# A Perceiver layer with a mixture of experts: the wait for the last adding scatter, on GpSimd or on SyncE

## The chip, the core and the metric

One core of a Trainium2 chip runs the whole layer as one program. The metric is device time in microseconds (us): the median of several executions. A profile shows one execution, as a span from the first to the last instruction.

## What is computed

```python
x = x + xattn(layernorm(x), ctx, ctx, mask, ...)   # 16 heads, 16 batches, 64 queries against 512 keys
x = x + attn(layernorm(x), Wq1, Wk1, Wk2, Wproj)   # running sums along the sequence
x = x + ffn(layernorm(x), router, gating, up, down)

def ffn(x):                                        # 8 experts, the best 2 of each of 1024 tokens
    probs = softmax(x @ router)
    weights, indices = top_k(probs, 2)
    full = sum over the 2 picks of one_hot(indices) * softmax(weights)
    h = silu(x @ gating[e]) * (x @ up[e])
    return sum over e of (h @ down[e]) * full[:, e]
```

## The kernel before

The program runs in three stages, one for each line of the reference. Each product of 32-bit numbers is made as three products of rounded parts (lines 1302 to 1304). This case is about the last stage and about how the program ends.

**The last stage.** Routing sorts the 2 x 1024 picks into tiles of 128 rows, each tile for one expert; how many tiles there are is known on the chip alone (`used_tiles`, from 16 to 23; the data here give 19). Before that, SyncE has written the residual rows to `out` (`residual_row`, line 362, semaphore `rows_kept`), so that each tile's result only has to be added to it. For each tile GpSimd gathers the rows of the tokens (`tokens`, line 513) and the weights of the picks (`share_slots`, line 520); TensorE, ScalarE and VectorE make the expert's products; VectorE scales the result into `y_sb` (line 1254, semaphore `y_out`); and GpSimd adds it to `out` with an indirect DMA that adds (`result`, line 528). That DMA is called the adding scatter here. Two tiles can add to the same row, so each scatter waits until the one before has landed (`y_stored`, line 527). The weights of the experts are loaded by SyncE, in a loop over the experts (lines 379 to 382) that is ahead of the products.

**The order on GpSimd.** The first 16 tiles are written out (`tile`, line 541). From there on the list goes by nested branches (`tiles_from`, lines 563 to 571): if the number of tiles is t, `tail` for the last tile, and if it is more, one more tile and so on. `tail` issues the last scatter, whose landing raises a semaphore of its own, `last_landed`, by 16, and waits for the last gathers, which were issued for a tile that never comes (line 556). Behind the branches stands one line:

```python
            tiles_from(full)
            pool.wait_ge(last_landed, 16)
```

**The end of the program.** All five engines work inside one block. Where the block ends, each engine runs a DRAIN, and then a barrier follows: each engine reports to GpSimd, GpSimd releases all, and the program is over. No source line stands for these instructions; the profile puts them on line 55. SyncE's own list ends with the loop over the experts.

Of the kernel before, what the change touches and what calls it, by code (L numbers as in the profile page):

```python
# [48 lines left out]
def program(nc, x, ctxT, mask, wq, bq, wk, wv, bv, wf, bf, wq1, bq1, wk1, bk1, wk2, bk2, wproj, bproj, router,  # L49
# [5 lines left out]
    with ExitStack() as stack:  # L55
        def sem(name):
            return stack.enter_context(nc.semaphore(name))
# [170 lines left out]
        share_in, last_landed = [sem(f"share_in{n}") for n in range(2)], sem("last_landed")  # L228
# [76 lines left out]
        @block.sync  # L305
        def _(sp):
            x_tiles = x.rearrange("(i p) d -> p i d", p=P)
            sp.dma_start(resid[:, 0:2, :], x_tiles[:, 0:2, :]).then_inc(x_in[0], 16)
            sp.dma_start(resid[:, 2:4, :], x_tiles[:, 2:4, :]).then_inc(x_in[1], 16)
            sp.dma_start(wq_raw, wq.rearrange("p (c n) -> p c n", c=2)).then_inc(wq_in, 16)  # L310
            sp.dma_start(resid[:, 4:8, :], x_tiles[:, 4:8, :]).then_inc(x_in[2], 16)
            sp.dma_start(wk_raw, wk.rearrange("p (c n) -> p c n", c=2)).then_inc(wk_in, 16)
            sp.dma_start(wv_raw, wv.rearrange("p (c n) -> p c n", c=C)).then_inc(wv_in, 16)
            sp.dma_start(bq_col[:, :], bq).then_inc(cols_in, 16)
            sp.dma_start(bv_col[:, :], bv).then_inc(cols_in, 16)
            sp.dma_start(bf_row, bf.partition_broadcast(P)).then_inc(cols_in, 16)
            sp.dma_start(router_sb[:, :, :], router).then_inc(cols_in, 16)
            sp.dma_start(bk1_col[:, :], bk1).then_inc(cols_in, 16)
            sp.dma_start(bq1_col[:, :], bq1).then_inc(cols_in, 16)
            sp.dma_start(bk2_col[:, :], bk2).then_inc(cols_in, 16)  # L320
            sp.dma_start(wf_raw, wf.rearrange("p (c n) -> p c n", c=C)).then_inc(wf_in, 16)

            def load(b, first=False):

                if first:
                    sp.wait_ge(w_lo, 2)
                else:
                    sp.wait_ge(ctx_lo_done, b * 2)
                sp.dma_start(ctx_raw[:, :, :], ctxT[b].rearrange("p (c n) -> p c n", c=C)).then_inc(ctx_in, 16)
                if not first:  # L330
                    sp.wait_ge(mask_done, b)
                for half in range(2):
                    sp.dma_start(mask_raw[64 * half:64 * half + 64, :], mask[b]).then_inc(mask_in, 16)

            load(0, first=True)
            with sp.Fori(1, B) as b:
                load(b)

            weights = [wk1, wq1, wk2, wproj]
            sp.wait_ge(kv_mm, B * 8)  # L340
            for n in range(4):
                if n >= 2:
                    sp.wait_ge(l2_lo, n - 1)
                sp.dma_start(l2_raw[n % 2][:, :, :], weights[n].rearrange("p (c n) -> p c n", c=C)).then_inc(l2_in[n], 16)
                if n == 1:
                    sp.wait_ge(o_done, NT)
                    sp.dma_start(bproj_row[:, :], bproj.partition_broadcast(P)).then_inc(bproj_in, 16)


            def piece(e, n):  # L350
                at = e if isinstance(e, int) else bass.ds(e, 1)
                src = (gate_up if n < 2 else down)[at, n % 2]
                sp.dma_start(w_raw[n].rearrange("p a c n -> p (a c n)") if n < 2 else w_raw[n].rearrange("p c n -> p (c n)"),
                             src if isinstance(e, int) else src.rearrange("a p n -> (a p) n")).then_inc(piece_in[n], 16)

            def normed_row(i):
                sp.wait_ge(xn3_kept, i + 1)
                sp.dma_start(normed_rows[P * i:P * i + P, :], xn3[:, i, :]).then_inc(xn3_stored, 16)

            def residual_row(i):  # L360
                sp.wait_ge(l2_done, i + 1)
                sp.dma_start(out[P * i:P * i + P, :], resid[:, i, :]).then_inc(rows_kept, 16)

            sp.wait_ge(l2_lo, 3)
            sp.wait_ge(wp_split, 1)
            piece(0, 0)
            sp.wait_ge(l2_mm, 6 * STEPS)
            piece(0, 1)
            for i in range(NT - 2):
                normed_row(i)  # L370
                residual_row(i)
            sp.wait_ge(o_lo_done, 2 * STEPS)
            for n in (2, 3):
                piece(0, n)
            for i in range(NT - 2, NT):
                normed_row(i)
            for i in range(NT - 2, NT):
                residual_row(i)
            with sp.Fori(1, EXPERTS) as e:
                for n in range(4):  # L380
                    sp.wait_ge(piece_lo[n], e * PIECE_PARTS[n])
                    piece(e, n)

        @block.gpsimd
        def _(pool):
# [177 lines left out]
            def tiles_from(t):  # L563
                if t == SLOT_TILES:
                    tail(t - 1)
                    return
                with pool.If(tiles == t):
                    tail(t - 1)
                with pool.If(tiles > t):
                    tile(t)  # L570
                    tiles_from(t + 1)

            tiles_from(full)
            pool.wait_ge(last_landed, 16)

        @block.scalar
        def _(act):
# [1099 lines left out]
```

## Time and profile before

| | |
|---|---|
| runs | 1148.2 us median of 3 (1146.28, 1148.2, 1150.23) |
| the profiled execution | 1151.95 us, its span 1150.2 us |
| TensorE busy | 1099.7 us, 96% of the span |
| VectorE / ScalarE / GpSimd busy | 889.8 / 590.2 / 214.9 us |
| mean granted TensorE clock | 0.98 of full speed |
| DMA | 96.73 MB, 84 GB/s over the span |

Busy time counts an engine's own work: waiting, branches, DRAIN and semaphores aren't in it. They show in the rows of the sequencers, whose names end in q (POOLq is GpSimd's, SPq SyncE's). A DMA that GpSimd issues has a row of its own for the time in which GpSimd writes it, and its landing is told apart from that row.

### The profile page before, as it was taken

Reading aid. Unit: us, or ns where it says so; the run is one execution under the profiler, and the core shown is the slowest. Engines: PE = TensorE matmul, PEld = TensorE weight load, DVE = VectorE, ACT = ScalarE, POOL = GpSimd, SP = SyncE. Lnnn points to the kernel's source line nnn. Section 1 sums busy time; section 2 is a strip of 40 time slices with the busy share of each in tenths; the row PEclk is TensorE's granted clock in tenths of the full one; section 3 lists DMA queues with packets and bytes.
Section 4 is the critical chain, followed back from the end, with each engine's and each line's share of the span. In section 5 each row is a group of like instructions: output and inputs, shape, how many; then the busy total and the mean of one; then the engine's idle time right before and its main releaser. Section 6 shows DMA issues by size and latency. Waiting matters only on the chain.

```text
span 1150.2 us, 18952 instructions
## 1 busy us (share of the span) xinstructions
PE 1099.7 (96%) x5862; PEld 938.8 (82%) x5863; DVE 889.8 (77%) x1703; ACT 590.2 (51%) x1092; POOL 214.9 (19%) x200
## 2 busy tenths in 40 slices
PE   5999999999999999999989899988999999999995
PEld 4788888888888888888868889978788888888884
DVE  6599899998989989899887998968367666466461
ACT  3677667677766667666644322232154534344330
POOL 2411100111101111001103223122123233132231
PEclk9999999999999999999998979988999999999998
DMA  6211011110111110111012200073355656366211
GB/s 229 92 47 38 10 46 46 46 46 3 43 46 46 46 45 2 44 46 46 1 68 89 74 1 0 1 292 136 126 187 171 230 179 211 96 216 203 70 32 17
DMA packets 20245, 96.73 MB, mean 84 GB/s; under 512 B 4256, under 2 KB 4272, under 8 KB 13040
## 3 DMA queue, kind: packets, MB, share of 16 engines
q1 hardware_dynamic: 15152, 86.54, 21.0%
q0 software_dynamic: 5056, 9.72, 4.4%
q8 instruction: 20, 0.33, 0.1%
q14 instruction: 17, 0.14, 0.0%
HBM read 87.85 MB, written 9.18 MB: 84 GB/s over the span
## 4 chain that ended last, share of the span: by engine, by line
PE 80%; DVE 11%; ACT 3%; issue 3%; DMA 1%; DVEq 0%; POOL 0%; ACTq 0%; SPq 0%; POOLq 0%
PE proj L1302 11%; PE proj L1303 10%; PE proj L1304 10%; PE turn L1419 3%; PE gate L1302 3%; PE up L1304 3%; PE gate L1303 3%; PE up L1302 3%; PE gate L1304 3%; PE up L1303 3%; PE y_ps L1303 3%; PE y_ps L1304 3%; PE y_ps L1302 3%; PE mix L1363 3%; PE score L1409 2%
## 5 line engine op out<-in xcount | busy, mean ns | idle before, releaser
L831 DVE TENSOR_TENSOR w_lo<-w_raw,w_hi 128x2048 fp32r<-128x2048 f32 x48 | 108.4, 2290 | 46.1 <-ACT w_hi L765 26.5
L414 POOL TENSOR_TENSOR qbd_lo<-qT,qbd_hi 32x256 fp32r<-32x256 f32 x64 | 47.8, 747 | 477.1 <-PE score L1410 454.3
L672 ACT ACTIVATE keys<-proj 64x512 fp32r<-64x512 f32 x128 | 75.9, 593 | 103.5 <-PE proj L1304 101.8
L765 ACT ACTIVATE w_hi<-w_raw 128x2048 fp32r<-128x2048 f32 x48 | 90.1, 1910 | 51.3 <-PE y_ps L1304 32.4
L800 ACT ACTIVATE gate_tanh<-gate 128x512 f32<-128x512 f32 x38 | 22.7, 598 | 162.0 <-PE up L1304 162.0
L1302 PE MATMUL proj<-ctx_hi,wk_hi 128*128 128x512 f32 x256 | 101.8, 397 | 1.9 <-issue 0.8
L1302 PE MATMUL proj<-wv_hi,ctx_hi 128*128 128x512 f32 x256 | 103.0, 402 | 0.0
L1303 PE MATMUL proj<-wv_lo,ctx_hi 128*128 128x512 f32 x256 | 100.5, 393 | 0.0
L1304 PE MATMUL proj<-wv_hi,ctx_lo 128*128 128x512 f32 x256 | 100.3, 392 | 0.0
L1303 PE MATMUL proj<-ctx_lo,wk_hi 128*128 128x512 f32 x256 | 100.1, 391 | 0.0
L1304 PE MATMUL proj<-ctx_hi,wk_lo 128*128 128x512 f32 x256 | 100.0, 391 | 0.0
L929 DVE CUSTOM_DVE_ANT_0 soft<-score,mask_add 128x512 f32<-128x512 f32 x128 | 86.0, 688 | 18.0 <-issue 14.2
L677 ACT ACTIVATE soft<-soft,neg_max 128x512 f32<-128x512 f32 x128 | 92.2, 724 | 13.3 <-DVE neg_max L929 12.2
L831 DVE TENSOR_TENSOR keys<-proj,keys 64x512 fp32r<-64x512 f32 x128 | 88.1, 688 | 11.5 <-ACT keys L672 8.6
L681 ACT ACTIVATE pt_both<-turn 128x512 fp32r<-128x512 f32 x128 | 72.8, 596 | 37.4 <-PE turn L1419 37.0
L831 DVE TENSOR_TENSOR pt_both<-turn,pt_both 128x512 fp32r<-128x512 f32 x128 | 86.3, 684 | 3.0 <-ACT pt_both L681 2.0
L528 POOL DMA_INDIRECT out<-y_sb,added_to x19 | 45.0, 2370 | 229.8 <-DVE y_sb L1254 229.8
L1241 DVE SCALAR_TENSOR_TENSOR silu<-gate_tanh,gate 128x512 f32<-128x512 f32 x38 | 26.1, 688 | 72.3 <-ACT gate_tanh L800 72.1
L1363 PE MATMUL mix<-pt_both,v_both 128*128 128x256 f32 x512 | 73.6, 290 | 2.2 <-DVE aT L964 2.2
L941 DVE TENSOR_SCALAR soft<-soft,row_inv 128x512 f32<-128x512 f32 x128 | 70.0, 547 | 4.5
L1363 PEld LDWEIGHTS mix<-pt_both,v_both 128*128 128x128 f32 x512 | 66.9, 191 | 7.6 <-DVE aT L964 2.4
L1419 PE MATMUL turn<-ident,soft 128*128 128x128 f32 x512 | 69.7, 275 | 0.0
(263 smaller groups left out, 2857.3 us busy)
## 6 DMA issues: line engine op xcount, KB each, us to landing
w_raw<-in_gate_up SPq DMA_DIRECT2D x16, 2048.0 KB, 8.0
ctx_raw<-in_ctxT SPq DMA_DIRECT2D x16, 1024.0 KB, 4.8
w_raw<-in_down SPq DMA_DIRECT2D x16, 1024.0 KB, 6.4
mask_raw<-in_mask SPq DMA_DIRECT2D x32, 128.0 KB, 2.5
l_raw<-in_wk SPq DMA_DIRECT2D x2, 1024.0 KB, 6.0
normed_rows<-xn SPq DMA_DIRECT2D x8, 256.0 KB, 9.0
out<-resid SPq DMA_DIRECT2D x8, 256.0 KB, 9.1
resid<-in_x SPq DMA_DIRECT2D x2, 512.0 KB, 3.7
```

The costliest lines, as they stand in the source:

```text
L672: nc.scalar.activation(keys[own, j, half, :], proj[u % 2][own, :], ACT.Copy).then_inc(kv_hi, 1)
L677: nc.scalar.activation(probs[:, j % 4, :], scores[:, j % 2, :], ACT.Exp, bias=neg_max[:, j:j + 1], scale=-1.0, accum_out=row_sum[:, j:j + ...
L681: nc.scalar.activation(pt_both[:, 0, j, :, :], turn[j % 2][:, :].rearrange("p (c n) -> p c n", c=C), ACT.Copy).then_inc(pt_hi_done, 1)
L765: nc.scalar.activation(hi, raw, ACT.Copy).then_inc(piece_hi[n], 1)
L831: return nc.vector.tensor_tensor(out_lo, whole, hi.bitcast(F32), ALU.subtract)
L929: nc.vector.tensor_tensor_reduce(out=scores[:, j % 2, :], in0=score[j % 2][:, :], in1=mask_add[:, :], scale=-SCALE, scalar=3e38, op0=ALU.a ...
L941: nc.vector.tensor_scalar(probs[:, j % 4, :], probs[:, j % 4, :], row_inv[:, j:j + 1], None, ALU.mult).then_inc(p_done, 1)
L1302: pe.matmul(out_, l_hi, r_hi, start=first, stop=False)
L1303: pe.matmul(out_, l_hi, r_lo, start=False, stop=False)
L1304: return pe.matmul(out_, l_lo, r_hi, start=False, stop=last)
L1363: last = pe.matmul(mix[k % 2][:, 256 * n:256 * n + 256], v_both[:, kt, m, :, :].rearrange("p l n -> p (l n)"), pt_both[:, :, m, kt, :], st ...
L1419: last = pe.transpose(turn[j % 2][:, P * kt:P * kt + P], probs[:, j % 4, P * kt:P * kt + P], ident[:, :])
```

## The change

The wait on `last_landed` leaves the end of GpSimd's list and becomes the last thing on SyncE's.

```diff
@@ -380,6 +380,7 @@
                 for n in range(4):
                     sp.wait_ge(piece_lo[n], e * PIECE_PARTS[n])
                     piece(e, n)
+            sp.wait_ge(last_landed, 16)
 
         @block.gpsimd
         def _(pool):
@@ -571,7 +572,6 @@
                     tiles_from(t + 1)
 
             tiles_from(full)
-            pool.wait_ge(last_landed, 16)
 
         @block.scalar
         def _(act):
```

GpSimd's list, its end, before: the innermost branch, for a 23rd tile (there can be no more), and what follows it. The semaphores in brackets are those that a row waits for.

```order
L569 COMPARE_AND_BRANCH
L520 DMA slot_share<-share_rows,share_of 128x1 [waits y_out]
L528 DMA out<-y_sb,added_to 1024x512 [waits y_stored,y_out] x2
L569 UNCONDITIONAL_BRANCH [waits xg_in1]
L55 UNCONDITIONAL_BRANCH [waits last_landed]
```

Here the last row carries the wait that the change removes. The same place in the changed kernel (its lines are numbered one higher from 383 on):

```order
L568 UNCONDITIONAL_BRANCH [waits xg_in1]
L570 COMPARE_AND_BRANCH
L521 DMA slot_share<-share_rows,share_of 128x1 [waits y_out]
L529 DMA out<-y_sb,added_to 1024x512 [waits y_stored,y_out] x2
L570 UNCONDITIONAL_BRANCH [waits xg_in1]
```

The last row of before is gone; nothing stands any more between the branches and the DRAIN.

SyncE's list, its end (the loop over the experts, and the way to the DRAIN), before:

```order
L353 ISA [waits piece_lo3]
L353 DMA w_raw<-in_down 128x2048
L379 REGISTER_ALU
L379 COMPARE_AND_BRANCH
L55 UNCONDITIONAL_BRANCH
```

Here nothing is waited for once the last weights are issued. And in the changed kernel:

```order
L353 ISA [waits piece_lo3]
L353 DMA w_raw<-in_down 128x2048
L379 REGISTER_ALU
L379 COMPARE_AND_BRANCH
L55 UNCONDITIONAL_BRANCH [waits last_landed]
```

SyncE's last row, the way to its DRAIN, now carries the wait. No instruction of any other engine has moved.

## Rows read from the trace of the kernel before

**Rows 1.** The page: busy per engine (part 1), chain that ended last (part 4).

```profile
PE 1099.7 (96%) x5862; PEld 938.8 (82%) x5863; DVE 889.8 (77%) x1703; ACT 590.2 (51%) x1092; POOL 214.9 (19%) x200
...
PE 80%; DVE 11%; ACT 3%; issue 3%; DMA 1%; DVEq 0%; POOL 0%; ACTq 0%; SPq 0%; POOLq 0%
```

**Rows 2.** Windows: stretch, length, busy us (instructions) per engine, clock, DMA share.

```profile
795.00:1078.00 283.00, 279.56 (x1325) 232.08 (x1324) 174.34 (x167) 110.41 (x116) 78.55 (x46) 1.00 0.55 182
1078.00:1138.00 60.00, 58.52 (x276) 47.91 (x274) 30.17 (x31) 19.86 (x22) 16.14 (x10) 1.00 0.17 29
1138.00:1150.00 12.00, 0.15 (x1) 0.00 (x0) 0.75 (x1) 0.00 (x0) 1.57 (x1) 0.62 0.16 19
```

**Rows 3.** Timeline, 1138 us to the end: start, duration, engine, line.

```profile
1138.39 0.75 DVE L1254 TENSOR_SCALAR y_sb<-y_ps,slot_share 128x512 f32<-128x512 f32 x1 [3.30 <-PE y_ps L1304]
1139.97 1.57 POOL L528 DMA_INDIRECT out<-y_sb,added_to  x1 [6.35 <-DVE y_sb L1254]
```

**Rows 4.** Tile `out`, from 1139 us on: issue to landing of its DMA.

```profile
DMA to landing us min/median/max: 4.8/4.8/4.8
```

**Rows 5.** Line 55, the program's end: duration in ns three times, start us.

```profile
L55 POOLq EVENT_SEMAPHORE  x2: 17/17/17, 1150.0 to 1150.1; - x2
L55 SPq DRAIN  x1: 13/13/13, 1065.3 to 1065.3; - x1
L55 ACTq DRAIN  x1: 8/8/8, 1132.7 to 1132.7; - x1
L55 PEldq DRAIN  x1: 190/190/190, 1138.0 to 1138.0; - x1
L55 DVEq DRAIN  x1: 74/74/74, 1141.0 to 1141.0; - x1
L55 POOLq COMPARE_BRANCH  x1: 38/38/38, 1144.8 to 1144.8; - x1
L55 POOLq DRAIN  x1: 4977/4977/4977, 1145.0 to 1145.0; - x1
L55 SPq EVENT_SEMAPHORE  x1: 17/17/17, 1150.1 to 1150.1; - x1
```

**Rows 6.** DMA by queue, 1139 to 1151 us: packets, MB, share.

```profile
q0 software_dynamic: 144, 0.22, 15.8%
q14 instruction: 1, 0.01, 0.2%
```

**Rows 7.** DMA, 1144.9 to 1150 us.

```profile
DMA packets 0, 0.00 MB, mean 0 GB/s; under 512 B 0, under 2 KB 0, under 8 KB 0
```

**Rows 8.** Line 1670, the barrier at the program's start, columns as in rows 5.

```profile
L1670 SPq DRAIN  x1: 7/7/7, 0.2 to 0.2; - x1
...
L1670 POOLq DRAIN  x1: 174/174/174, 0.4 to 0.4; - x1
...
L1670 POOL MEMSET const-uint8-127<- x1: 102/102/102, 0.4 to 0.4; 128x1 uint8 x1
```

**Rows 9.** All DMAs that GpSimd issues: count, KB each, us to landing.

```profile
xg<-normed_rows,token_of POOLq DMA_INDIRECT x21, 7.3
slot_share<-share_rows,share_of POOLq DMA_INDIRECT x19, 4.8
out<-y_sb,added_to POOLq DMA_INDIRECT x19, 4.8
...
share_rows<-share POOLq DMA_DIRECT2D x1, 8.0 KB, 2.5
```

**Rows 10.** SyncE's last DMAs (timeline), and its longest wait at line 55.

```profile
1054.85 10.25 SPq L353 DMA_DIRECT2D w_raw<-in_down  x2
...
SPq L55 <- PEq L55: 84.8, 1, 84.8
```

**Rows 11.** Line 569, from 1130 us on: GpSimd's last branch out of the tiles.

```profile
L569 POOLq COMPARE_BRANCH  x1: 55/55/55, 1139.9 to 1139.9; - x1
```

**Rows 12.** DMA by queue, 1141.65 to 1142.15 us.

```profile
q14 instruction: 1, 0.01, 5.5%
```

## The prediction

> **What bounds the kernel now.** I read the page first: TensorE is busy for 96% of the span and has 80% of the chain [rows 1], so for most of the run nothing that GpSimd or SyncE does can matter. That is an average, and the change touches only the end, so the windows come next. From 795 us to 1138 us TensorE is busy for 279.56 of 283 us and 58.52 of 60 us; in the last 12 us it has one instruction, VectorE one and GpSimd one [rows 2]. Those 12 us are a tail in which no engine computes for more than 2.3 us in all, and the question is what it is made of.
>
> The timeline gives the start of it: VectorE writes the last `y_sb` until 1139.14 (1138.39 + 0.75), and GpSimd's last adding scatter stands at 1139.97 for 1.57 us, to 1141.54 [rows 3]. Its data land 4.8 us after its start, at 1144.8 [rows 4]. Then line 55, the end of the block, which isn't counted as busy and therefore stands neither in the windows nor in the timeline. Four engines have run their DRAIN long before, in 8 to 190 ns, the last of them VectorE at 1141.0. GpSimd's branch that waits for `last_landed` runs at 1144.8, as the landing does; its DRAIN starts at 1145.0 and takes 4977 ns, to 1150.0; and the barrier's last rows follow at 1150.0 and 1150.1 [rows 5]. So the end is a chain of four pieces: scatter issue, landing, DRAIN, barrier.
>
> The DRAIN is the strange piece. No packet of any DMA moves from 1144.9 on [rows 7], so for all of its 4.98 us it waits for no transfer in flight, and GpSimd has no other instruction there. It isn't the usual price either: GpSimd's DRAIN at the program's start took 174 ns, behind small memsets and ahead of any DMA of its own [rows 8]. What lies between the two are 60 DMAs that GpSimd issued (21 + 19 + 19 + 1) [rows 9]; 4977 / 60 is 83 ns for each. That would fit work that goes through what was issued, but no row says so, and I don't need it: what matters is whether the 4.98 us run beside the landing or only after it.
>
> **The change, part by part.** *Removed from GpSimd:* the branch with the wait, 38 ns at 1144.8 [rows 5]. With it goes the reason why the DRAIN starts no earlier than 1145.0. What is late next is GpSimd itself: the last branch out of the tiles runs at 1139.9 [rows 11], so its sequencer is free from 1140.0, and the engine is free when the scatter's row ends, at 1141.54 [rows 3].
>
> *The DRAIN, started earlier.* The trace has no DRAIN of GpSimd with a transfer in flight, so its cost is bounded. From below: all of its 4.98 us counts from when the sequencer arrives, 1140.0, which ends at 1145.0, a gain of 5.0. From above: nothing of it counts until the scatter has landed, which is what happens now; the end stays at 1150.0 and the gain is 0. A loss is not excluded, and is a rival below. Between them lies the case in which it counts from where GpSimd has finished with the scatter: 1141.54 + 4.98 = 1146.5. I take that one, by the nearest row: at the start the DRAIN stood at 0.4 beside a memset of 102 ns that also began at 0.4 [rows 8], and a 174 ns DRAIN reaches past the end of that memset, so it waits for the engine's own work and then does its own. The gain is 1145.0 - 1141.54 = 3.46 us, and with the starts rounded to a tenth I write 3.4.
>
> *Added to SyncE:* the wait. Nothing is queued behind it but SyncE's DRAIN (13 ns) and its report to the barrier [rows 5]; its last loads went out at 1054.85 and its sequencer has sat at the barrier for 84.8 us [rows 10]. It passes when the scatter lands, 1144.8. GpSimd now needs 0.2 us from there to its DRAIN (1144.8 to 1145.0), and SyncE will need about that to its own: it reports at 1145.0 to 1145.1. That is 1.4 us ahead of 1146.5, so the cost is nothing as long as the DRAIN covers it; were the DRAIN free, SyncE would be the last, and would hold the gain to 1150.0 - 1145.1 = 4.9. So 4.9 is the most that the change can give.
>
> *The barrier* stays as it is: 0.2 us from GpSimd's report to the end (1150.0 to 1150.2).
>
> *All else* costs nothing, because no instruction of TensorE, VectorE or ScalarE has moved and GpSimd's list is the same up to its last branch. The landing itself keeps its 4.8 us: the change adds no transfer beside its 144 packets [rows 6].
>
> **Sum.** 3.4 us off a span of 1150.2 gives 1146.8; the profiled execution took 1151.95, so 1148.55 on its scale. It lies 3.75 above the median of the runs shown; on the median's scale the forecast is 1148.2 - 3.4 = 1144.8 us. About 0.3% is what a measurement of this kernel can tell from no change, and that is 3.4 us: the forecast lies on that edge.
>
> **A rule against the rows.** GpSimd's DRAIN at the end shows 4977 ns where the other engines show 8 to 190 [rows 5]. The Trainium skill's page "VectorE: DVE Perf Modes", section "The DRAIN you can't avoid", puts the DRAINs of a program's frame at a constant of about 12 ns, on all five engines. By that figure GpSimd's DRAIN would be worth nothing to hide, the program would end with the landing in both kernels, and the change would give 0; the 4977 ns are measured, so the trace decides against it here. Read as 12 ns of DRAIN and the rest a wait on the scatter, it is rival 1.
>
> **Rivals.**
> 1. *The DRAIN counts from the landing* (chance 0.17). It would wait for the scatter in flight first and do its 4.98 us afterwards. For it: the only long DRAIN that we see began right after a landing, and the trace can't tell a tail that follows a landing from work that follows an arrival. Against it: nothing moves in that time [rows 7]. It gives 1144.8 + 4.98 = 1149.8 for the DRAIN's end, a gain of 0.2 at most: 1148.0 us.
> 2. *The DRAIN runs beside the scatter's issue* (0.14). Its work would belong to the sequencer alone, and would end at 1145.0; SyncE's report at 1145.1 decides. A gain of 4.9: 1143.3 us. Against it: the DRAIN at the start outlasted the memset.
> 3. *GpSimd's next instructions aren't there* (0.12). In the tail one read of instructions takes place, between 1141.65 and 1142.15 [rows 12], behind GpSimd's branch of 1139.9, which jumps over four unused tiles. Now it is hidden by the wait for the landing. If GpSimd needs it, its DRAIN can't start before 1142.2, and ends at 1147.2: a gain of 2.8, so 1145.4 us. Against it: the other engines end there too, and the read can be one of theirs. The Trainium skill's page "Runtime: NRT & Kernel Launch", section "Instruction fetch mechanics", says that a taken branch to outside the two pages at hand must wait for a fetch. By that rule this rival is what happens if the jump leaves them, which no row here shows.
> 4. *Slower: a second pass* (0.05). If the DRAIN goes through what was issued and, finding one transfer not landed, starts over, then a DRAIN begun at 1141.54 meets the scatter in flight. It decides whether that one is looked at before 1144.8: then a second 4.98 us begins at 1146.5 and ends at 1151.5, 1.5 us later than now: 1149.7 us. Two further passes would be needed for over 0.3%, for which nothing speaks; the same holds for a poll that slows the landing.
> 5. *The change doesn't do what it says* (0.02): something else, still on GpSimd, waits for the landing, and the time stays at 1148.2 us. In the list nothing does.
>
> **How the numbers follow.** The forecast has 0.50. It is split evenly by the edge at 3.4 us, since the runs shown differ by 2 us from their median. Faster by over 0.3%: half of the forecast (0.25), nearly all of rival 2 (0.13), a little of rival 3 (0.03), together 0.41. Slower by over 0.3%: a part of rival 4 and a stray median, 0.03. The rest, 0.56, lies within 0.3%. The range reaches from rival 2 less 0.7 us for the scatter of medians (1142.6) to rival 1 plus 0.7 (1148.7); rival 4 and stray medians are left out.
>
> **What would show it.** In the profile after: GpSimd's DRAIN at line 55 starts between 1140 and 1142.3 (on this trace's clock), and lasts to about 1146.5; if it counts from the issue's end, it shows as about 6.5 us from 1140.0 or as 4.98 from 1141.5. SyncE's DRAIN moves from 1065.3 to about 1144.9, and stays short. The barrier follows GpSimd's DRAIN by 0.2 us. The prediction is wrong if the DRAIN still ends 5 us after the landing (rival 1), if it ends before SyncE's (rival 2), or if anything ahead of 1138 us differs.

## The result, and the profile after

The changed kernel takes 1146.96 us (median of 22 runs, 1142.85 to 1149.16) where the kernel before takes 1149.54 (22 runs): a ratio of 0.9975, 95% interval 0.9967 to 0.9982. That is 0.25% off, by the ratio 2.9 us (2.1 to 3.8), while the two medians lie 2.6 us apart. It is less than the 0.3% that the prediction set as its edge, and the interval does not reach 1. The forecast was 3.4 us.

The end of the program, line 55, in the profile after. It answers to [rows 5]; columns are the count, the duration in ns (least, median, most) and the start of the first and the last in us.

```profile
L55 POOLq EVENT_SEMAPHORE  x2: 17/17/17, 1145.7 to 1145.8; - x2
...
L55 POOLq DRAIN  x1: 6882/6882/6882, 1138.8 to 1138.8; - x1
L55 DVEq DRAIN  x1: 74/74/74, 1139.7 to 1139.7; - x1
L55 SPq COMPARE_BRANCH  x1: 38/38/38, 1143.2 to 1143.2; - x1
L55 SPq DRAIN  x1: 13/13/13, 1143.3 to 1143.3; - x1
L55 SPq EVENT_SEMAPHORE  x1: 17/17/17, 1145.8 to 1145.8; - x1
```

The timeline of the last computing instructions after, from 1137 us on (start, duration), and the landing of the last scatter, from the view of the tile `out`. They answer to [rows 3, 4].

```profile
1137.07 0.75 DVE L1254 TENSOR_SCALAR y_sb<-y_ps,slot_share 128x512 f32<-128x512 f32 x1 [3.30 <-PE y_ps L1304]
1138.64 1.57 POOL L529 DMA_INDIRECT out<-y_sb,added_to  x1 [6.35 <-DVE y_sb L1254]
```

```profile
DMA to landing us min/median/max: 4.5/4.5/4.5
```

The DRAIN no longer stands behind the landing: it starts at 1138.8, while the scatter is still being issued, and lasts 6.88 us, to 1145.7. The landing is seen in the branch of SyncE that waited for it, at 1143.2; SyncE's DRAIN follows at 1143.3 and the barrier waits 2.4 us more for GpSimd. So the end is now 2.7 us behind the landing (1143.2 to 1145.9), where it was 5.4 (1144.8 to 1150.2) [rows 5]: the change is worth 2.7 us here, 0.23% of 1149.5, inside the interval of the timed runs.

The two spans differ by more, 1150.2 and 1145.9. The rest is that the last `y_sb` itself starts 1.3 us earlier, and that the scatter landed 0.3 us sooner (4.5 us after its start, where the runs below with SyncE's wait took 4.6 to 5.0). The execution after was 1.0 us behind the other at 575 us and 1.3 us ahead at 783, by the starts of the same instructions, and kept that to the end. In this stretch the granted clock was 0.91 in the one execution and 0.96 in the other. The windows from 575 to 795 us, before and then after (columns as in [rows 2]):

```profile
575.00:795.00 220.00, 202.64 (x1372) 188.53 (x1370) 184.25 (x277) 72.47 (x137) 52.18 (x54) 0.91 0.20 71
```

```profile
575.00:795.00 220.00, 196.15 (x1376) 180.68 (x1374) 185.15 (x281) 73.00 (x139) 52.93 (x55) 0.96 0.20 72
```

The clock there can't be put down to the change: the waits stand behind this stretch, and the first kernel of the experiments, which keeps GpSimd's wait, had 0.96 in it too. This is why the tail is read here from the landing on, and not by subtracting spans.

One number doesn't fit the forecast. The scatter's row ends at 1140.21 (1138.64 + 1.57); with 4.98 us from there the DRAIN would be over at 1145.2. It was over at 1145.7.

### The profile page after: what moved, and what is told of

Same layout as the page of the kernel before. It is cut to its first block, busy times and chain, and to the rows that moved or that the text cites. A ratio compares the mean times of both kernels' runs of the same rounds, so it can differ in the third digit from the quotient of the medians.

```text
span 1145.9 us, 18952 instructions
## 1 busy us (share of the span) xinstructions
PE 1093.1 (95%) x5862; PEld 930.6 (81%) x5863; DVE 889.2 (78%) x1703; ACT 589.7 (51%) x1092; POOL 214.8 (19%) x200
## 4 chain that ended last, share of the span: by engine, by line
PE 79%; DVE 12%; issue 3%; ACT 3%; DMA 1%; POOL 0%; DVEq 0%; ACTq 0%; SPq 0%; POOLq 0%
PE proj L1302 11%; PE proj L1303 10%; PE proj L1304 10%; PE turn L1419 3%; PE gate L1302 3%; PE up L1304 3%; PE gate L1303 3%; PE gate L1304 3%; PE up L1303 3%; PE up L1302 3%; PE y_ps L1303 3%; PE y_ps L1304 3%; PE y_ps L1302 3%; PE mix L1363 3%; PE score L1409 2%
## 5 line engine op out<-in xcount | busy, mean ns | idle before, releaser
L929 DVE CUSTOM_DVE_ANT_0 soft<-score,mask_add 128x512 f32<-128x512 f32 x128 | 85.9, 688 | 18.4 <-issue 14.5
```

The source lines that it names most:

```text
L929: nc.vector.tensor_tensor_reduce(out=scores[:, j % 2, :], in0=score[j % 2][:, :], in1=mask_add[:, :], scale=-SCALE, scalar=3e38, op0=ALU.a ...
```

## The experiments

Each ratio is to the kernel before, run beside it. Where no ratio is given the kernel ran once, and only its rows are read.

**One half of the change alone.** The wait on SyncE is added, the one on GpSimd kept.

```diff
                     piece(e, n)
+            sp.wait_ge(last_landed, 16)
```

> The kernel before with the wait on SyncE added and the one on GpSimd kept: one half of the change alone. If the gain comes only from GpSimd's DRAIN starting earlier, this has none of it: DRAIN of 4.9 to 5.1 us right after the landing, ratio 0.998 to 1.002. If an idle SyncE at the barrier, or anything else about where SyncE waits, had a part in the gain, the ratio is below 0.998.

Measured: 1149.01 us, ratio 0.9997 (0.9985 to 1.0008), and a DRAIN of 4977 ns. SyncE's wait costs nothing that shows, and the gain comes from GpSimd's half.

```profile
L55 POOLq COMPARE_BRANCH  x1: 38/38/38, 1143.3 to 1143.3; - x1
L55 SPq DRAIN  x1: 13/13/13, 1143.4 to 1143.4; - x1
L55 POOLq DRAIN  x1: 4977/4977/4977, 1143.4 to 1143.4; - x1
```

**What the DRAIN's time hangs on: more DMAs.** In the kernel before, GpSimd issues 60 more, small ones.

```diff
                 share_slots(t, t % 2)
+                if 1 <= t < TOP * TOK // P:
+                    for n in range(4):
+                        nc.gpsimd.dma_start(spare_rows[t * 4 + n], minus_half[:, :]).then_inc(spare_in, 16)
+                if t == TOP * TOK // P:
+                    pool.wait_ge(spare_in, 16 * 60)
```

> The kernel before with 60 more small DMAs (128 x 8 numbers, to a spare array) issued by GpSimd in its idle time, four in each of the tiles 1 to 15; the output doesn't use them. Theory 1, the DRAIN goes through every DMA that GpSimd has issued since the start: 120 of them, so 9.5 to 10.5 us of DRAIN instead of 4.98, and an end 5 us later (ratio about 1.004). Theory 2, the DRAIN is a fixed piece of work of GpSimd after any DMA: 4.9 to 5.1 us and a ratio within 0.998 to 1.002. Theory 3, it depends on the last transfers alone: the same 4.98.

Measured: the DRAIN took neither 10 us nor 5 but 1.75, so the end came earlier: 1146.7 us, ratio 0.9968 (0.9952 to 0.9983). No theory had that. It rules out the fixed piece, and it rules out that a DRAIN always goes through every DMA since the start of the program. Line 56 of this kernel is the line 55 of the others:

```profile
L56 POOLq COMPARE_BRANCH  x1: 38/38/38, 1138.9 to 1138.9; - x1
L56 POOLq DRAIN  x1: 1751/1751/1751, 1139.1 to 1139.1; - x1
```

**A DRAIN in every tile**, in GpSimd's idle time, in the changed kernel.

```diff
                 if t >= 1:
+                    nc.gpsimd.drain()
                     result(t - 1, 1 - t % 2)
```

> The changed kernel with a DRAIN on GpSimd in every tile, between the last gather and the wait for y_sb, where GpSimd is idle for some 12 us. Theory 1 (work for each DMA issued since the last DRAIN): the first ones are short, since few are outstanding, the last one has two scatters to go through and ends within 0.3 us of the landing; the end follows SyncE's report, about 5 us ahead of before and 2.3 us ahead of the changed kernel, ratio 0.995 to 0.997. If a DRAIN goes through all DMAs since the start of the program, whether seen by a DRAIN or not, each DRAIN is longer than the one before it, and the last still takes 5 us. Theory 2 (a fixed piece): every DRAIN takes about 5 us and the end is that of the changed kernel, 0.9975.

Measured: 1143.95 us, ratio 0.9952 (0.9937 to 0.9967), as theory 1 had it for DRAINs that clear what they have seen. The end of this kernel:

```profile
L55 POOLq EVENT_SEMAPHORE  x2: 17/17/17, 1142.6 to 1142.7; - x2
...
L55 POOLq DRAIN  x1: 4896/4896/4896, 1137.6 to 1137.6; - x1
...
L55 SPq COMPARE_BRANCH  x1: 38/38/38, 1142.4 to 1142.4; - x1
L55 SPq DRAIN  x1: 13/13/13, 1142.6 to 1142.6; - x1
```

The duration of 4896 ns looks like the old one and is another thing: the row starts 4.8 us ahead of the landing and ends 0.1 us after it (1142.5 against 1142.4), with SyncE's. So a DRAIN with a transfer in flight waits for it. The DRAINs in the tiles show it too. Of the 18, the longest begins in the tile whose gather of shares was issued at 1046.4 (the line of the DRAIN in this kernel, and the gather's time to landing):

```profile
L552 POOLq DRAIN  x1: 14505/14505/14505, 1041.5 to 1041.5; - x1
```

```profile
DMA to landing us min/median/max: 9.5/9.5/9.5
```

It ends at 1056.0, right after that gather's landing (1046.4 + 9.5 = 1055.9). So do the others: 17 of the 18 end 0.16 to 0.17 us after the landing of their newest gather, and the first one 0.34 us. The next scatter isn't held up, as its row in the timeline shows (2.5 us after the DRAIN's end, released by `y_sb`):

```profile
1058.57 1.62 POOL L529 DMA_INDIRECT out<-y_sb,added_to  x1 [11.22 <-DVE y_sb L1255]
```

**The DRAIN begun behind the scatter's issue.** In the changed kernel, a small memset and a wait for it stand between the scatter and the end.

```diff
             tiles_from(full)
+            nc.gpsimd.memset(eps_tile[:, :], EPS).then_inc(tables_made, 1)
+            pool.wait_ge(tables_made, 15)
```

> The changed kernel with a small memset on GpSimd behind the last scatter and a wait for it, so that the DRAIN starts when GpSimd has finished with the scatter, still ahead of the landing. In the changed kernel the DRAIN ended 5.43 us after the scatter's row, 0.45 us more than the 4.98 us of before. If its work starts only when the engine is free, as forecast, the DRAIN here takes 5.0 to 5.6 us and ends at the same distance from the scatter's row (5.4 to 5.8 with the memset). If the work had begun beside the scatter's issue, the end moves back by up to 1.6 us.

Measured: the DRAIN took 5.28 us, within what was expected, but the reason given for it was not what decided.

```profile
L55 POOLq EVENT_SEMAPHORE  x2: 17/17/17, 1144.7 to 1144.8; - x2
...
L55 POOLq DRAIN  x1: 5283/5283/5283, 1139.3 to 1139.3; - x1
L55 SPq COMPARE_BRANCH  x1: 38/38/38, 1142.1 to 1142.1; - x1
```

Its end, 1144.6, lies 2.5 us behind the landing (1142.1), as in the changed kernel (1143.2 to 1145.7), though the two DRAINs began 2.8 and 4.4 us ahead of it. So the end of a DRAIN that begins early hangs on the landing, and some 2.5 of its 5 us did not run ahead of it in either.

**How many DMAs are left when the program ends.** Four kernels set that number; the first and the fourth have the wait on SyncE, the second and the third on GpSimd. One DRAIN in tile 15 leaves 11 DMAs to the end, one in tile 10 leaves 26, one in every tile leaves 2.

```diff
                 if t >= 1:
+                    if t == 15:
+                        nc.gpsimd.drain()
                     result(t - 1, 1 - t % 2)
```

> The changed kernel with one DRAIN on GpSimd, in tile 15, which leaves 11 DMAs issued after it when the program ends. Theory A (a DRAIN goes twice through the DMAs that GpSimd has issued since the last DRAIN, some 41 ns for each and each time; the first pass can run ahead of the landing, the second can't): the last DRAIN ends 0.4 to 0.6 us after the landing, and the end is within 0.5 us of the kernel with a DRAIN in every tile; ratio 0.994 to 0.997. Theory B (a fixed piece of 2.5 us follows the landing, and the DRAINs in every tile only happened to be over in time): it ends 2.5 us after the landing, as in the changed kernel.

Measured: 1145.1 us, ratio 0.9959 (0.9943 to 0.9976). The DRAIN ends at 1144.1, 0.5 us after the landing: theory A.

```profile
L55 POOLq DRAIN  x1: 5231/5231/5231, 1138.9 to 1138.9; - x1
...
L55 SPq COMPARE_BRANCH  x1: 38/38/38, 1143.6 to 1143.6; - x1
```

The kernel before with the DRAIN in every tile (the edit of that kernel above, in the kernel before):

> The kernel before, its wait still on GpSimd, with a DRAIN in every tile: undoes the change and keeps the new DRAINs. If the change is worth only what of the last DRAIN it takes from behind the landing, it is worth 0.1 to 0.3 us here: the last DRAIN starts 0.17 us after the landing, takes 0.15 to 0.3 us for 2 DMAs, and the ratio is 0.994 to 0.998, as with the wait on SyncE. If the place of the wait has a worth of its own, the end is 2.6 us later than there.

Measured: 1144.96 us, ratio 0.9955 (0.9939 to 0.9971), a DRAIN of 212 ns. Beside 0.9952 (0.9937 to 0.9967) with the wait on SyncE, the place of the wait can't be told apart any more by time.

```profile
L55 POOLq COMPARE_BRANCH  x1: 38/38/38, 1142.5 to 1142.5; - x1
L55 POOLq DRAIN  x1: 212/212/212, 1142.7 to 1142.7; - x1
```

The kernel before with one DRAIN, in tile 10 (`if t == 10`):

> The kernel before, its wait on GpSimd, with one DRAIN in tile 10: 26 DMAs are issued after it. Theory A: the last DRAIN takes 26 x 82 ns and a little, 2.1 to 2.3 us, instead of 4.98. If one DRAIN clears nothing: 4.98. If its time hangs on packets and not on the number of DMAs, about the same as theory A, since the 26 are of the same kinds.

```profile
L55 POOLq DRAIN  x1: 2190/2190/2190, 1141.6 to 1141.6; - x1
```

2.19 us, as theory A had it. The same DRAIN in tile 10 of the changed kernel:

> The changed kernel with one DRAIN in tile 10: 26 DMAs are issued after it. Theory A (two passes of 41 ns for each DMA, the second after the landing): the last DRAIN ends 26 x 41 ns and a little, 1.0 to 1.2 us, after the landing; with the wait on GpSimd the same 26 took 2.19 us from its start. If all of the work could run ahead of the landing but for a last look, it ends 0.1 to 0.3 us after it.

```profile
L55 POOLq EVENT_SEMAPHORE  x2: 17/17/17, 1142.5 to 1142.5; - x2
...
L55 POOLq DRAIN  x1: 6012/6012/6012, 1136.4 to 1136.4; - x1
...
L55 SPq COMPARE_BRANCH  x1: 38/38/38, 1141.3 to 1141.3; - x1
```

It ends at 1142.4, 1.1 us after the landing. Theory A again.

**Fewer than 60 more.** The edit of the 60, for the tiles 1 to 5, 1 to 9 and 1 to 11.

> The kernel before with 20 more small DMAs on GpSimd, four in each of the tiles 1 to 5 (60 of them had shortened the last DRAIN to 1.75 us). Theory A by the number of DMAs: 80 x 82 ns and a little, 6.5 to 6.7 us. By their packets (5056 in the kernel before; the 60 small ones had added 1920, so 20 add 640): 5.5 to 5.7 us. If more DMAs always shorten it, as with the 60: under 4.9 us.

> The kernel before with 36 more small DMAs (four in each of the tiles 1 to 9), 96 in all. With 80 the last DRAIN took 6.61 us, with 120 only 1.75, as 21 DMAs would. If something clears the count when about 100 are outstanding, this is still below it: 96 x 82 ns, 7.8 to 8.0 us. If the small DMAs are cleared for another reason, a time that fits fewer than 90.

> The kernel before with 44 more small DMAs (four in each of the tiles 1 to 11), 104 in all. If the count is cleared when about 100 are outstanding, 4 to 6 remain: a DRAIN of 0.35 to 0.55 us. If not, 8.5 to 8.7 us.

The DRAINs of the three, in that order:

```profile
L56 POOLq DRAIN  x1: 6610/6610/6610, 1142.7 to 1142.7; - x1
```

```profile
L56 POOLq DRAIN  x1: 7917/7917/7917, 1142.5 to 1142.5; - x1
```

```profile
L56 POOLq DRAIN  x1: 5262/5262/5262, 1143.0 to 1143.0; - x1
```

The first two are what the number of DMAs gives and not what their packets give (5.5 to 5.7 us for 20). The third missed: 5.26 us fits 64 DMAs, and neither 4 to 6 nor 104. Above 96, then, some seem to be cleared without a DRAIN: by the durations 99 of 120 are gone at the end, and 40 of 104. That they are cleared is read from the durations alone. The rule by which it happens is open, and so is what it costs where it happens.

All in one table. The upper part has DRAINs that start behind the landing, with their duration; the lower part has those that start ahead of it, with their end minus SyncE's branch.

| DMAs since the last DRAIN | kernel | us | 82 ns each + 48 ns, or 41 ns each + 41 ns |
|---|---|---|---|
| 2 | a DRAIN in every tile, wait on GpSimd | 0.212 | 0.21 |
| 26 | a DRAIN in tile 10, wait on GpSimd | 2.190 | 2.18 |
| 60 | before | 4.977 | 4.97 |
| 80 | 20 more | 6.610 | 6.61 |
| 96 | 36 more | 7.917 | 7.92 |
| 2 | a DRAIN in every tile | 0.1 | 0.12 |
| 11 | a DRAIN in tile 15 | 0.5 | 0.49 |
| 26 | a DRAIN in tile 10 | 1.1 | 1.11 |
| 60 | after | 2.5 | 2.50 |

The 82 ns are the slope from 2 to 96 DMAs, (7917 - 212) / 94. The lower formula is one half of it and a small constant that the four rows fit.

DRAINs that are in neither part bear it out. The one in tile 15 has the first 49 DMAs ahead of it, and began while the last of these, a gather, was still to be issued:

```profile
L553 POOLq DRAIN  x1: 11479/11479/11479, 1060.5 to 1060.5; - x1
```

The gather landed at 1069.9 and the DRAIN ended 2.1 us later, where the lower formula gives 2.05. The one in tile 10 of the changed kernel has 34 ahead of it and ended 1.4 us after the landing (1.44), and the DRAINs in every tile have 3 and ended 0.16 us after it (0.16).

Two things stay open. That the other half of the work is done while the transfer is in flight is read from the two durations, and no row shows what GpSimd does in either half. And all these DMAs move 128 rows each, from 0.5 KB to 256 KB in all, so a price for each DMA can't be told from a price for each row.

## Why the prediction was right, and where a step missed

- **What bounds the end** was as read: scatter, landing, DRAIN, barrier. The two executions do differ ahead of 1138 us, one of the prediction's own signs of being wrong: the last `y_sb` starts 1.3 us apart. Neither wait stands ahead of any work before it, and the stretch in which the lead arose had another clock.
- **SyncE's wait costs nothing.** Right: its DRAIN is over 2.4 us ahead of the barrier's release, and alone it changes nothing (0.9997, 0.9985 to 1.0008).
- **The DRAIN starts earlier.** Right, and earlier than the engine is free: the row starts at 1138.8, which with the 1.3 us between the two executions is 1140.1 on the clock of the trace before, in the range given.
- **"It counts from where GpSimd has finished with the scatter"** is the step that failed. It gave 1141.54 + 4.98 and a gain of 3.46 us. In fact the DRAIN waits for the scatter's landing and then has half of its work still to do: 60 x 41 ns, 2.5 us, and the gain is 2.7 us by the rows. The other half no longer stands behind the landing, and that is what was won. The row that misled was the DRAIN at the start [rows 8], which had no DMA of GpSimd ahead of it.
- **"83 ns for each ... I don't need it."** The division was right (82 ns measured); that it wasn't needed was not. The number of DMAs, and the halving at the landing, set the size of the gain, and what was left to win. The row with 60 DMAs shows why the one duration couldn't tell: a DRAIN that starts behind the landing has both halves in one piece.
- **Rival 1** (it counts from the landing) holds for one half of the work, which is why the truth lies between it and the forecast. **Rival 2** is out: the DRAIN outlasts SyncE's report by 2.4 us. **Rival 3** gave 2.8 us, nearly the measured gain, by a wrong cause: GpSimd's DRAIN begins at 1138.8, some 0.1 us after its last branch (1138.6 and 55 ns) and 1.5 us ahead of the one read of instructions in the tail of the kernel after (the DMAs by queue between 1140.3 and 1140.85 us),

```profile
q14 instruction: 1, 0.01, 3.9%
```

  and the DRAIN behind the memset, which begins at 1139.3 with that read between 1139.3 and 1139.6, ends just as far behind the landing. What the Trainium skill's page "Runtime: NRT & Kernel Launch" (section "Instruction fetch mechanics") says of a taken branch out of the two pages at hand, that it waits for a fetch, did not come into play in this tail. **Rival 4** is out as it was priced: the end is 2.5 us behind the landing, and no second 4.98 us follow. That a part of the work is still to do after the landing it had right.
- **The rule on DRAINs.** The Trainium skill's page "VectorE: DVE Perf Modes" (section "The DRAIN you can't avoid") has about 12 ns, on all five engines, for the DRAINs that the runtime puts ahead of a kernel and behind it. The prediction held this against the rows of line 55, which stand at the end of the kernel's own block. SyncE's 13 ns and ScalarE's 8 there are near that figure; TensorE's 190 and VectorE's 74 aren't, and GpSimd's runs from 212 ns to 7.9 us with the number of its DMAs. So the figure can't be carried over to these rows.
- **The edge.** The size fell from 3.4 to 2.7 us by the rows (2.9 timed), to the lower side of 0.3%, where the largest of the three chances stood. That side was luck as far as the forecast goes: its own 3.4 us stood on the edge, and the term that it had too large decided. The measured 1146.96 us lies 2.2 us above the forecast of 1144.8; 1.3 of these are the starting point, a median of three runs of 1148.2 that became 1149.54 with 22, and the rest is the gain.

Not tried: the kernel with no wait for the last landing at all, and a DRAIN that begins less than 2.5 us ahead of the landing. That GpSimd's DRAIN waits for its own transfers in flight is shown here, but leaving out the wait was not run.

## What to carry to other kernels

Read the end of a program from the last landing on, in the rows of the sequencers, since busy time leaves out a DRAIN of 5 us. Where GpSimd issues many DMAs, put a DRAIN of its own into an idle stretch of GpSimd late in the program: here, in every tile or in tile 15, that takes 0.4 to 0.5% off the time. The timed intervals of tile 15 (0.9943 to 0.9976) and of moving the wait (0.9967 to 0.9982) overlap, but the rows tell them apart: the program ends 0.4 to 0.7 us behind the landing with these DRAINs, 2.7 us with the moved wait alone and 5.4 before. With a DRAIN in every tile the place of the wait no longer matters. Two halves of one cost may sit on two sides of an event; a duration measured with every transfer landed ahead of it doesn't tell how much of it can be hidden.

## What the runs showed of the hardware that was not expected

- A DRAIN of GpSimd that began behind the landing took 82 ns for each DMA that GpSimd had issued since its last DRAIN (2 to 96 of them, 0.5 to 256 KB each, all of 128 rows). One that began before the newest had landed ended some 41 ns for each (2 to 60 of them) after that landing.
- With 104 and 120 DMAs it took less, 5.26 and 1.75 us: 64 and 21 by the same rule. What became of the others is open.
- A DRAIN of GpSimd with transfers in flight lasted until they had landed, up to 14.5 us.
